# A spatial buffer of a convolution and attention kernel with its two inner axes exchanged

**Profiler page.** One profiled execution on the slowest core, in us unless ns is written; L12 is line 12 of the kernel. 1 busy time (PEld: TensorE's weight loads), 2 busy tenths in 40 slices (PEclk: granted clock), 3 DMA queues, 4 the chain that ended last, 5 costly groups with the idle time before them and its releaser, 6 DMA issues.

```text
span 4268.1 us, 56479 instructions
## 1 busy us (share of the span) xinstructions
PE 3990.3 (93%) x21202; PEld 3264.3 (76%) x21202; DVE 3034.1 (71%) x2829; ACT 1697.8 (40%) x2912; POOL 209.8 (5%) x376
## 2 busy tenths in 40 slices
PE   4659999999999999999999999999999999999998
PEld 2356879969797787968789686996879778796867
DVE  7988877789767868688587885778876787853020
ACT  3413662247412663136521465224641257212420
POOL 1000000100000000100001000010000000010000
PEclk9879799999999769997699877997899979999979
DMA  4372213712173221822128221462217322260002
GB/s 115 89 177 73 60 41 81 189 51 69 34 177 88 55 59 31 208 63 61 40 57 196 59 60 29 108 168 55 59 34 174 85 60 59 46 155 23 1 3 31
DMA packets 164716, 344.11 MB, mean 81 GB/s; under 512 B 110336, under 2 KB 110576, under 8 KB 164432
## 3 DMA queue, kind: packets, MB, share of 16 engines
q1 hardware_dynamic: 141392, 255.36, 24.2%
q0 software_dynamic: 23040, 84.95, 9.1%
HBM read 189.27 MB, written 150.99 MB: 80 GB/s over the span
## 4 chain that ended last, share of the span: by engine, by line
PE 84%; DVE 9%; issue 3%; ACT 3%; DMA 1%; POOL 0%; SPq 0%; DVEq 0%; ACTq 0%; POOLq 0%
PE banks L936 14%; PE banks L937 14%; PE banks L942 14%; PE banks L961 12%; PE banks L951 6%; PE banks L1003 5%; PE banks L967 5%; PE banks L968 5%; DVE feat L702 4%; PE banks L1013 3%; PE banks L974 3%; DVE e_lo L725 2%; PE banks L990 1%; ACT z L529 1%; DMA feat<-feats_d 1%
## 5 line engine op out<-in xcount | busy, mean ns | idle before, releaser
L702 DVE SCALAR_TENSOR_TENSOR feat<-xin,w,feat 96x1536 f32<-96x1536 f32 x540 | 943.8, 1808 | 45.7 <-ACT feat L488 44.6
L936 PE MATMUL banks<-e_hi,a_hi 96*96 96x384 f32 x1728 | 597.8, 346 | 41.0 <-ACT a_hi L572 41.0
L961 PEld LDWEIGHTS banks<-mats,z 96*96 96x96 f32 x3072 | 538.5, 259 | 95.4 <-issue 76.9
L936 PE MATMUL banks<-e_hi,wp_hi 96*96 96x384 f32 x1728 | 587.8, 341 | 24.1 <-DVE x L780 12.7
L937 PE MATMUL banks<-e_lo,a_hi 96*96 96x384 f32 x1728 | 594.9, 345 | 0.0
L937 PE MATMUL banks<-e_lo,wp_hi 96*96 96x384 f32 x1728 | 586.8, 340 | 0.0
L702 DVE SCALAR_TENSOR_TENSOR feat<-xin,wv,feat 96x1536 f32<-96x1536 f32 x288 | 520.7, 1808 | 82.7 <-ACT feat L488 82.7
L702 DVE SCALAR_TENSOR_TENSOR feat<-xin,wh,feat 96x1536 f32<-96x1536 f32 x288 | 520.6, 1808 | 72.8 <-ACT feat L488 72.0
L961 PE MATMUL banks<-mats,z 96*96 96x96 f32 x3072 | 532.7, 350 | 9.7 <-ACT z L529 9.7
L500 ACT ACTIVATE sqjunk<-feat 96x1536 bf16<-96x1536 f32 x192 | 284.1, 1480 | 228.4 <-DVE feat L702 224.9
L563 ACT ACTIVATE res<-banks 96x768 f32<-96x768 f32 x96 | 77.6, 808 | 728.8 <-PE banks L942 728.8
(11 more groups left out here) (145 smaller groups left out, 5306.2 us busy)
## 6 DMA issues: line engine op xcount, KB each, us to landing
feats_d<-feat SPq DMA_DIRECT2D x160, 576.0 KB, 4.0
feat<-feats_d SPq DMA_DIRECT2D x160, 576.0 KB, 6.8
feat<-in_x SPq DMA_DIRECT2D x48, 576.0 KB, 6.6
res<-in_x POOLq DMA_DIRECT2D x96, 288.0 KB, 4.0
out<-x POOLq DMA_DIRECT2D x96, 288.0 KB, 2.8
out<-res POOLq DMA_DIRECT2D x96, 288.0 KB, 4.4
xin<-in_x SPq DMA_DIRECT2D x32, 792.0 KB, 9.0
xin<-in_x SPq DMA_DIRECT2D x16, 684.0 KB, 10.2
```

The costliest lines, as they stand in the source:

```text
L702: dve.scalar_tensor_tensor(out=dst, in0=src, scalar=taps_w[d](k), in1=dst, op0=ALU.mult, op1=ALU.add).then_inc(tap_done, 1)
L936: pe.matmul(dst, whi[:, t, :], rows(e_hi, a0, n, dx), start=(t == CENTRE_FIRST[0]), stop=False)
L961: last = pe.matmul(ps[0:H, c * W:(c + 1) * W], z[:, :, 4 * g + c], w_dft, start=(c == 0), stop=(c == 3), skip_group_check=True)
```

**Starting point.**

| what | value |
|---|---|
| device time, median of 3 runs | 4261.14 us (4232.29 to 4263.75) |
| profiled execution: its time, its span | 4269.87 us, 4268.1 us |
| mean granted TensorE clock | 0.897 |
| busy: PE, PEld (weight load) | 3990.3 us (93%), 3264.3 us (76%) |
| busy: DVE, ACT, POOL | 3034.1 us (71%), 1697.8 us (40%), 209.8 us (5%) |
| share of the chain that ended last | PE 84%, DVE 9%, issue 3%, ACT 3% |
| of it by line | L961 12%, L967 5%, L968 5%, L1003 5%, L1013 3%, L974 3% |

**Task.**

```python
q, k, v = jnp.split(conv1x1(x, w_qkv), 3, axis=1)
q = softmax(q.reshape(b, nh, d, N)); k = softmax(k.reshape(b, nh, d, N)); v = v.reshape(b, nh, d, N)
context = jnp.einsum('bhdn,bhen->bhde', k, v)
out = conv1x1(jnp.einsum('bhde,bhdn->bhen', context, q).reshape(b, c, h, w), w_proj)
x_fft = jnp.fft.fftn(x, axes=(-2, -1)).real
x_mid = gelu(conv1x1(x_fft, w_q1), approximate=False)
qf = jnp.fft.ifftn(conv1x1(x_mid, w_q2), axes=(-2, -1)).real
kf, vf = jnp.split(dwconv3x3(conv1x1(out, w_kv), w_kvconv), 2, axis=1)
attnf = softmax(jnp.einsum('bhdn,bhen->bhde', l2norm(qf), k) * temperature)
return conv1x1(jnp.einsum('bhde,bhen->bhdn', attnf, vf).reshape(b, c, h, w), w_projf)
```

**Modification.**

`z` has the order (w, channel, h) in place of (w, h, channel). The stationary planes of the transform, `z[:, c, :]`, are then contiguous, and `ctx_rows` reads its moving operand `z[:, :, h]` with a step of 96 elements. The evictions to `z` write runs of four rows (`u_rows`) or two rows (`kv_rows`) for each channel, and read PSUM in that order; the eviction to `t_sp`, whose layout stays, writes runs of eight channels and reads PSUM with a step of 49 elements.

```diff
-        z = nc.alloc_sbuf_tensor_at("z", [W, H, C], F32, offset=lo0)
+        z = nc.alloc_sbuf_tensor_at("z", [W, C, H], F32, offset=lo0)
...
-                    act.activation(z[:, g * TR:(g + 1) * TR, :], ps[0:W, 0:TR * C].rearrange("p (r c) -> p r c", c=C),
+                    act.activation(z[:, :, g * TR:(g + 1) * TR], ps[0:W, 0:TR * C].rearrange("p (r c) -> p c r", c=C),
                                    ACT.Identity).then_inc(stage_evac, 1)
...
-                        act.activation(t_sp[:, :, ch0 + 8 * g:ch0 + 8 * g + 8].rearrange("p v c -> p c v"),
-                                       ps[0:H, 0:8 * NV].rearrange("p (c v) -> p c v", v=NV), func).then_inc(stage_evac, 1)
+                        act.activation(t_sp[:, :, ch0 + 8 * g:ch0 + 8 * g + 8],
+                                       ps[0:H, 0:8 * NV].rearrange("p (c v) -> p v c", v=NV), func).then_inc(stage_evac, 1)
...
-                    act.activation(z[:, 2 * g:2 * g + 2, :], ps[:, :, 0:C], ACT.Exp)
+                    act.activation(z[:, :, 2 * g:2 * g + 2], ps[:, :, 0:C].rearrange("p r c -> p c r"), ACT.Exp)
...
-                            last = pe.matmul(ps[0:H, c * W:(c + 1) * W], z[:, :, 4 * g + c], w_dft, start=(c == 0), stop=(c == 3),
+                            last = pe.matmul(ps[0:H, c * W:(c + 1) * W], z[:, 4 * g + c, :], w_dft, start=(c == 0), stop=(c == 3),
...
-                    last = pe.matmul(ctx_ps[0:C, 0:C], vrow[:, g % VROWS, r, :], z[:, 2 * g + r, :],
+                    last = pe.matmul(ctx_ps[0:C, 0:C], vrow[:, g % VROWS, r, :], z[:, :, 2 * g + r],
```

**Effect.** The edit saved 5.2% of the run time.

The kernel after takes 3995.42 us (median of ten runs, 3989.43 to 4001.9); the kernel before took 4234.98 us beside it (ten runs, 4176.38 to 4267.68). The ratio is 0.948, with a 95% interval of 0.944 to 0.952: faster by some 5%. It is taken from the faster runs of each kernel, six of ten before (4176.38 to 4235.33 us) and all ten after, so it lies above the 0.943 of the two medians. The profiled execution of before (span 4268.1 us) is as long as the longest of the ten; that of after has 3995.4 us.

A forecast was written before the change was run, and what follows sets the result against it. TensorE was taken to bound the transforms, VectorE leading beside the taps afterwards. Gains of 110, 56 and 13 + 29 us, less 14 for ctx_rows, net about 195 us; stalls may take 25: 4090 us, range 4000 to 4190.

The forecast's parts named there:

- The load: Transform matmuls, L961: contiguous planes save 75 ns a record; eight channels 2.65 us instead of 3.85, a transform 46 to about 33.
- The clock: Ten of sixteen transforms, mostly at half clock and some 62 us: a better fed array keeps full clock, 33 us each.
- The moving operand: ctx_rows, now stepped: 192 records per image from 95 to 170 ns cost 14 us, hidden behind taps except in last image.
- The floor set by VectorE: Stretches beside six units of twelve taps, seven images: 134 to 158 us become about 135, VectorE leading; some 110 us saved.
- Stalls of ScalarE: ScalarE's evictions to z, now writing in short runs: stalls may take some 25 us of the net gain.
- the second transforms: Rest of the second transforms, outside the stretches beside the taps: a gain of 4 x 5 + 3 x 12 = 56 us.
- the last image: Last image, beside which no taps run: a gain of 13 + 29 us.
- The way to the other side: Transforms stay at half clock and gain nothing; ctx_rows' 14 us in eight images outweigh six full-clock transforms: about 4310 us; slower by over 1% 0.09.

**Why the prediction was right in direction and too small in size.**

The main cause of the gain is that the transform's stationary operands no longer come in steps of 384 bytes. A record with a stepped plane took 170 to 175 ns at either clock, one with a contiguous plane 95 ns, and ten of the sixteen transforms with stepped planes lost the full clock. With contiguous planes, the sixteen transforms took 383 us less in all; the context sum, which now reads its moving operand in steps, gave 123 us back; with 13 us from the Gram product the traces are 273 us apart. Putting the stepped planes back, and nothing else, brought the kernel from 3995 to 4428 us.

- **The load: right.** The prediction priced the contiguous record from another line of the kernel, the context sum, and expected 75 ns less a record, a turn of eight channels of 2.65 us in place of 3.85 and a transform of about 33 us in place of 46. Measured: 95 ns, 2.65 us, and 31.9 to 34.0 us. The busy time of those matmuls fell by 235 us.
- **The clock: right.** The prediction expected a better fed array to hold the full clock in all transforms, where ten of sixteen had run at half. It held in all sixteen but for a few microseconds near the start of five, and was worth 165.5 us at the two lines whose operands the change leaves alone. That the loads are the reason was shown within one execution: with only the first transforms stepped, these took 49 to 62 us, and the second ones 32.6 us at the full clock. The windows of the last image before show what TensorE did as the clock fell (length, busy time and instructions of PE, PEld, DVE, ACT, POOL, then PEclk, DMA share, GB/s):

```profile
4032.00:4034.00 2.00, 2.00 (x14) 2.00 (x14) 0.00 (x0) 0.88 (x2) 0.00 (x0) 1.00 0.00 0
4034.00:4036.00 2.00, 2.00 (x7) 1.23 (x7) 0.00 (x0) 0.49 (x1) 0.00 (x0) 0.56 0.00 0
4036.00:4038.00 2.00, 2.00 (x9) 1.34 (x8) 0.00 (x0) 0.82 (x1) 0.00 (x0) 0.50 0.00 0
4080.00:4090.00 10.00, 10.00 (x34) 6.41 (x34) 0.00 (x0) 3.42 (x6) 0.00 (x0) 0.50 0.00 0
```

  The stepped transform began at 4029 us; the clock is 1.00 up to 4034 us, falls to 0.50 and is still there at its end, while PE counts as busy all along. The busy share does not show the wait for the operand: the matmul records of the transform were listed with 350 ns on average before and 252 ns after. The Trainium skill, "TensorE: Matmul & The Clock Gate", in "What's actually happening", says that a gate sets the clock by how busy the array has been recently. The run with only the first transforms stepped agrees if a matmul that waits for its operand does not count as busy there, which no run here shows by itself.
- **The moving operand: the size nearly right, the hiding wrong.** The prediction took 95 to 170 ns a record and 14 us an image, hidden behind VectorE's taps except in the last image. Measured: 176 ns, and the stage of k, v and context grew by 15.4 us an image, 123 us over all eight. Little of that was hidden: with a contiguous moving operand in its place (the context sum left out by that) the kernel took 3889 us, 106 us less.
- **The floor set by VectorE: wrong, and the largest part of what the forecast missed.** The prediction counted six units of twelve taps, 130 us, beside the rows, the first transform, k and v and half of the second transform of seven images. It put these stretches at 134 to 158 us before and at about 135 us after, VectorE then leading, and so allowed them a gain of 110 us in all. In the traces they took, from ScalarE's ninth eviction of the rows to its twenty-first of the second transform, 137 to 157 us before and 127 to 128 us after, a gain of 165 us. The stretch of the fourth image before, after, and with the context's moving operand packed (length, busy time and instructions of the taps, PEclk, DMA share, GB/s), and twelve taps in a row in the kernel after:

```profile
1913.58:2070.87 157.29, 127.67 (x75) 0.71 0.24 61
1825.47:1952.67 127.20, 122.79 (x72) 0.99 0.30 75
1785.19:1898.96 113.77, 113.77 (x67) 1.00 0.26 67
...
1839.98 20.84 DVE L702 SCALAR_TENSOR_TENSOR feat<-xin,w,feat 96x1536 f32<-96x1536 f32 x12
```

  VectorE did not lead after the change: over the seven stretches its taps waited 30 us for ScalarE (172 before), and ScalarE's squares, which need finished taps, waited 4 us for VectorE. Two things were off. Twelve taps take 20.84 us, 1.73 us each and not the listed 1.81, so six units are 125 us and not 130. And the count of six units is not rigid: with TensorE's context records short again the stretch was 114 us with some 66 taps in it, and ScalarE's squares then waited 41 us over the seven stretches. ScalarE gives out the next image's first taps at fixed places among its evictions, so shorter stages hand VectorE its work earlier, and the two shrink together. In the kernel after, VectorE's limit lay close below the time that TensorE took, not above it.
- **Stalls of ScalarE: they did not come.** The prediction took off some 25 us for evictions that write to z in short runs. They cost 504 ns in place of 505 (runs of four) and 336 in place of 328 (runs of two).
- **The evictions' order to t_sp: not on the path to any extent.** It made ScalarE's eviction cheaper, 495 ns in place of 844, but with the old order put back the kernel took 4012 us, at most 17 us more. Nearly all of the gain is the transform's operand.
- **The Gram product: put at nothing, 13 us.** Its operands do not change, but in the four images whose second transform ran at half clock it took 19.5 us in place of 16.2; the prediction's sum has no term for it.

The forecast was a net gain of 171 us from a kernel of 4261 us; the medians measured side by side give 240 us and the two traces 273 us. Of the 102 us between the forecast and the traces, 55 are the stretches beside the taps, 25 the stalls, 13 the Gram product, and the rest a few microseconds each in the second transforms and the last image. Set on the 4261 us that the forecast started from, the measured ratio gives 4039 us, inside the range of 4000 to 4190 us; the measured median of 3995 us lies 5 us below it. The way to the other side, a kernel that stays at half clock, did not come; its own terms (eight times 14 us lost, six times 13 us gained) give some 4295 us and not 4310.

**What to carry to other kernels.**

When a matmul's rate stays the same at half the clock, look at how its operands lie in memory: here a step of 384 bytes nearly doubled the time of a float32 record, as a stationary and as a moving operand alike, so a layout should favour the operand that is read more often (3072 records against 1536). Count the clock as a possible second cost of a stepped stationary operand, and read it from neighbouring lines whose operands did not change. Before you call another engine the floor of a stretch, see what that engine itself was waiting for: if its work is handed out by the stage that gets shorter, the wait shrinks with the stage. And price a run of its instructions from the start of one to the start of the next, since their listed lengths can overlap.

**What the runs showed of the hardware that was not expected.**

The step costs a moving operand as much as a stationary one: 176 ns and 170 to 175 ns, against 95 ns for either when packed. The Trainium skill, "Advanced Engine Details and Errata", in "SBUF Cachelines", says that an access that goes to another 16-byte line each time pays a penalty; the traces agree for steps of 384 bytes, and no run here tried a shorter step.

The two did not cost the clock alike. In the stage of k, v and context of the last image after, whose context records are as slow as the stepped transform's were, the clock stayed at 1.00 (length, then busy time and instructions of PE, PEld, DVE, ACT, POOL, PEclk, DMA share, GB/s):

```profile
3727.00:3790.00 63.00, 63.00 (x386) 62.75 (x385) 0.00 (x0) 27.59 (x98) 0.00 (x0) 1.00 0.00 1
```

These records alternate with the rows of k and v (L1003), so it is open whether the kind of operand or the work in between made the difference.

ScalarE showed a cost of steps on its writing side only. Writing single float32 elements in steps of 768 bytes took 844 ns for 392 elements; writing runs of eight while reading PSUM in steps of 196 bytes took 495 ns. Reading PSUM in steps of 384 bytes while writing runs of four took 504 ns for 384 elements, no more than reading it in order (505 ns). The evictions to t_sp and to z, first before, then after:

```profile
L539 ACT ACTIVATE t_sp<-banks 96x392 f32<-96x392 f32 x192 | 162.0, 844 | 236.1 <-PE banks L968 236.0
L529 ACT ACTIVATE z<-banks 96x384 f32<-96x384 f32 x192 | 84.8, 505 | 195.4 <-PE banks L990 195.4
...
L539 ACT ACTIVATE t_sp<-banks 96x392 f32<-96x392 f32 x192 | 95.1, 495 | 81.2 <-PE banks L968 81.1
L529 ACT ACTIVATE z<-banks 96x384 f32<-96x384 f32 x192 | 84.7, 504 | 195.8 <-PE banks L990 195.8
```

Whether a stepped transform loses the clock varied: ten of sixteen in the kernel before, fifteen of sixteen with the planes stepped in the new layout. A transform at half clock took 62 us and one at full clock 47.7 us, so the 91 us between the fastest and the slowest run of before would be some six transforms; that is an estimate, since one execution of it was traced. The mean granted clock of seven further runs of before bears it out: it falls from 0.924 in the shortest (4198.85 us) to 0.899 in the longest (4260.35 us), with the five others in that order between. The kernel after, in which the transforms keep the clock, varied by 12 us over its ten runs.
